# Layer-norm tokens and the residual base moved from VectorE to ScalarE in a fused graph and expert kernel

## The chip, the cores and the metric

One core of one Trainium2 chip runs the whole kernel. The metric is the device time of one launch in microseconds (us). The kernel before takes 2203.59 us, the median of three runs (2200.36 to 2206.17).

## What is computed

Twelve and a half thousand nodes with 256 features each go through a graph layer and then through a layer of eight experts, each with a residual:

```python
x = x + relu((segment_sum(LN(x)[src], dst) + LN(x)) @ weight1)   # 200,000 edges
t = LN(x)                                                        # tokens
probs = softmax(t @ router_w.T); rw, re = top_k(probs, 2); rw /= rw.sum()
moe = t + sum_e combine[:, e] * (gelu(t @ w1[e] + b1[e]) @ w2[e] + b2[e])
out = x + moe
```

LN(x) is (x - mean) / sqrt(var + 1e-5) over the 256 features of a node. The edges are sorted by destination. The output of a node is x + t + its experts' sum, so the kernel starts its expert sum from `base = x + t`.

## The kernel before, in words

First a table of the normalized features, split in two halves of fp16, is written to DRAM. Then the edges are worked through in 392 groups of 512, in 49 iterations of 8 groups (slots). For each group GpSimd issues 4 gathers (line 361, `pool.indirect_dma_start`, 1568 in all); each fetches 128 table rows by the indices in the tile `idx`. A group has its own slot of the buffer `rows`, and there are 8 slots. Before GpSimd gathers into a slot again it waits for the slot's index load (SyncE, line 323) and for `slot_free`, which TensorE counts up once it is past that slot. VectorE makes one-hot matrices of the destinations (line 498, `scalar_tensor_tensor` on `node_row` and `dst_f`, both in SBUF), and TensorE multiplies them with the gathered rows (line 764), which sums the edges of a destination tile in PSUM. A finished tile of 128 nodes is reduced by VectorE (line 529) and stored to DRAM by SyncE.

The expert work is laid between the groups. A unit m works on a pair of node tiles (2 x 128 rows). It has eight parts u = 0 to 7, one after each group of an iteration. In each part TensorE makes the hidden layer of expert u (line 793) and then the output of expert u-1 (line 809). ScalarE applies gelu with the bias to both halves of the hidden layer (line 961) and rounds the result into `hid_hi` (line 966). VectorE forms the remainder `hid_lo` (line 601) and adds the output of expert u-2 to the sum (line 617). In the same unit the front of the next pair is prepared: VectorE adds the nodes' own rows to the edge sums (line 633, part 0, both inputs in SBUF), TensorE transposes and multiplies them (lines 821 and 830), VectorE adds x (line 641, part 3, into `x1`) and takes mean and variance (lines 645 and 649, into `mv`), and from there 1/sqrt(var) in small Newton steps (lines 224 to 230, into `rstd`, parts 4 to 6). In part 6 it writes the normalized tokens `normed` (line 660). At the head of part 7 TensorE transposes them (line 852), ahead of the hidden layer of expert 7. ScalarE then rounds the transposed tokens into `tok_hi` (line 959), VectorE makes `tok_lo` (line 688), and at the end of part 7 VectorE writes `base` (line 693), which the sum starts from in part 2 of the next unit. SyncE loads the next x into `x1` after `base_ready`.

All order comes from semaphores and from each engine's own program order. The 49 pairs need 49 units with a front and one without. 48 of the units run in iterations 1 to 48, beside gathers. The last unit with a front, the unit without one and one last addition run after the last gather, alone.

Of the kernel before, what the change touches and what calls it, by code (L numbers as in the profile page):

```python
# [31 lines left out]
ACT = mybir.ActivationFunctionType  # L32
# [4 lines left out]
D = 256  # L37
HALVES = D // P
NODES, EDGES, EXPERTS = 12500, 200000, 8
# [28 lines left out]
def build(nc, x, src, dst, group_max, gw, router_t, w1, b1, w2, b2, out):  # L68
# [7 lines left out]
    with ExitStack() as stack:  # L76
        def sbuf(name, cols, dtype=F32, parts=P):
            return stack.enter_context(nc.sbuf_tensor(name, [parts, cols], dtype))
# [4 lines left out]
        def sem(name):  # L83
            return stack.enter_context(nc.semaphore(name))
# [21 lines left out]
        x1, self_rows = sbuf("x1", D2), sbuf("self_rows", 2 * D2, F16)  # L106
        base = sbuf("base", D2)
# [2 lines left out]
        acc, acc_out = sbuf("acc", D2), sbuf("acc_out", D2)  # L110
        stats, mv = sbuf("stats", 6 * LN_TILES), sbuf("mv", 4)
        half, work, rstd = sbuf("half", 2), sbuf("work", 2), sbuf("rstd", 2)
        ln_mv, ln_rstd, ln_nmr = (sbuf(n, 2 * LN_BUFFERS * LN_TILES) for n in ("ln_mv", "ln_rstd", "ln_nmr"))
        ln_half, ln_work = sbuf("ln_half", LN_TILES), sbuf("ln_work", LN_TILES)
        logit = sbuf("logit", 2 * EXPERTS)
# [17 lines left out]
        at = SLOTS * CHUNKS * D  # L133
# [31 lines left out]
        agg_ready, agg_added, agg_sum, agg_t = sem("agg_loaded"), sem("self_rows_added"), sem("agg_transposed_sum"), sem("agg_transposed")  # L165
        gnn_done, front, normed_ready, base_ready = (sem(n) for n in (
            "graph_product_done", "front_vector_step", "tokens_normed", "base_ready"))
        tok_t, tok_hi_ready, tok_lo_ready = sem("tokens_transposed"), sem("token_hi_ready"), sem("token_lo_ready")
        logits_done, route = sem("logits_done"), sem("route_vector_step")
        lead_ready, tanh_ready = sem("lead_ready"), sem("tanh_of_lead_ready")  # L170
# [203 lines left out]
        def _(v):  # L374
# [229 lines left out]
            def add_output(m, u):  # L604

                e = (u - 2) % EXPERTS
                v.wait_ge(y_done, m * EXPERTS + u + 1)
                v.wait_ge(y_added, m * EXPERTS + u + 2)
                if u == 6:
                    v.wait_ge(bias_added, m + 1)  # L610
                if e == EXPERTS - 1:
                    v.wait_ge(stored, m * 16 + 16)
                so_far = base if e == 0 else acc
                into = acc_out if e == EXPERTS - 1 else acc
                for h in (0, 1):
                    at = slice(h * D, (h + 1) * D)
                    ins = v.scalar_tensor_tensor(into[:, at], ps_y[e & 1][:, at],
                                                 comb[:, h * EXPERTS + e:h * EXPERTS + e + 1], so_far[:, at],
                                                 ALU.mult, ALU.add)
                ins.then_inc(y_added, 1)  # L620
# [33 lines left out]
                inverse_sqrt(v, v.wait_ge, rstd[:, :], mv[:, 1:4:2], half[:, :], work[:, :],  # L654
                             front, m * FRONT_STEPS + 3, steps=steps)

            def normalize(m):
                for h in (0, 1):
                    at = slice(h * D, (h + 1) * D)
                    ins = v.tensor_scalar(normed[:, at], x1[:, at], mv[:, 2 * h:2 * h + 1], rstd[:, h:h + 1],  # L660
                                          ALU.subtract, ALU.mult)
                ins.then_inc(normed_ready, 1)

            def part(m, u, has_front=True):

                if u == 0 and has_front:
                    add_self(m)
                if u == 1:
                    read_logits(m)
                if u == 2:  # L670
                    combine_weights(m)
                if u == 3 and has_front:
                    residual(m)
                if u == 6 and has_front:
                    scale(m, range(9, SQRT_STEPS))
                    normalize(m)
                add_output(m, u)
                if u == 1:
                    top_experts(m)
                if u == 4:  # L680
                    if has_front:
                        scale(m, range(0, 5))
                if u == 5:
                    if has_front:
                        scale(m, range(5, 9))
                if u == EXPERTS - 1 and has_front:
                    v.wait_ge(tok_hi_ready, m + 1)
                    v.tensor_tensor(tok_lo[:, :], ps_t[:, :], tok_hi[:, :].bitcast(F32),
                                    ALU.subtract).then_inc(tok_lo_ready, 1)
                hid_low(m, u)  # L690
                if u == EXPERTS - 1 and has_front:
                    v.wait_ge(normed_ready, m + 1)
                    v.tensor_tensor(base[:, :], x1[:, :], normed, ALU.add).then_inc(base_ready, 1)
                if u == 5:
                    add_bias(m)

# [214 lines left out]
        def _(act):  # L911
# [35 lines left out]
            wait_table(act)  # L947
            act.wait_ge(ready, 1)

            def unit(m, has_front=True):  # L950
                for e in range(EXPERTS):
                    if e == 4:
                        act.wait_ge(comb_td, m + 1)
                        act.activation(comb_t[:, :], ps_t[0:EXPERTS, 0:P2], ACT.Copy).then_inc(comb_tr, 1)
                    act.wait_ge(h_done, m * EXPERTS + e + 1)
                    at = (e & 1) * D2
                    if e == EXPERTS - 1 and has_front:
                        act.wait_ge(tok_t, m + 1)
                        act.activation(tok_hi[:, :], ps_t[:, :], ACT.Copy).then_inc(tok_hi_ready, 1)
                    for f in range(HALVES):  # L960
                        g = act.activation(ps_h[e & 1][:, f * P2:(f + 1) * P2],  # L961
                                           ps_h[e & 1][:, f * P2:(f + 1) * P2], ACT.Gelu,
                                           bias=b1_sb[:, e * HALVES + f:e * HALVES + f + 1])
                    g.then_inc(gel_ready, 1)
                    act.wait_ge(gel_ready, m * EXPERTS + e + 1)
                    act.activation(hid_hi[:, at:at + D2], ps_h[e & 1][:, :], ACT.Copy).then_inc(hid_hi_ready, 1)  # L966
                    if e == 1:
                        act.wait_ge(lead_ready, m + 1)
                        act.activation(tanh[:, :], lead[:, :], ACT.Tanh, scale=0.5).then_inc(tanh_ready, 1)
                    if e == 1 and has_front:  # L970
                        act.wait_ge(agg_sum, m + 2)
                        act.activation(agg, ps_t[:, :], ACT.Copy, scale=1.0 / FSCALE).then_inc(agg_t, 1)
                    if e == 2:
                        store_result(m)

            def store_result(m):

                act.wait_ge(y_added, m * EXPERTS + 4)
                act.dma_start(out[last_row_pair(UNITS - m)].rearrange("(h p) d -> p h d", p=P),
                              by_half(acc_out[:, :])).then_inc(stored, 16)  # L980
# [43 lines left out]
```

## Time and profile before

| | us |
|---|---|
| median of the runs | 2203.59 |
| the profiled execution's own time | 2201.15 |
| its span, first to last instruction | 2199.3 |
| TensorE matmul busy | 1916.7 (87%) |
| VectorE busy | 1580.0 (72%) |
| ScalarE busy | 723.4 (33%) |
| GpSimd busy | 1545.3 (70%) |
| mean granted TensorE clock | 0.973 |

Busy time leaves out register, branch, semaphore and DMA-issuing instructions. A busy TensorE is not one at its peak, since matmuls are pipelined. Which engine sets the time can't be read from these shares: GpSimd has one of the lowest.

### The profile page before, as it was taken

To read this page: it belongs to the slowest core of one execution; us is meant where nothing else is said; L and a number is where in the kernel's file an instruction comes from. 1 tells how busy PE (TensorE), PEld (TensorE's weight loads), DVE (VectorE), ACT (ScalarE), POOL (GpSimd) and SP (SyncE) were. 2 spreads that over 40 slices of the span, in tenths; PEclk is the share of its full clock that TensorE was granted. 3 is DMA by queue.
4 is the path that set the end of the run, shared out by engine and by line. 5 is a ranking of instruction groups with operands and counts; after the bars stand their busy time and mean duration, and the time that the engine had idled before them with its cause. 6 is when DMAs were issued, how large, how long until landed. Compare 5 with 4: busy or idle time off the path is not lost.

```text
span 2199.3 us, 53689 instructions
## 1 busy us (share of the span) xinstructions
PE 1916.7 (87%) x13064; PEld 1597.6 (73%) x13065; DVE 1580.0 (72%) x4196; ACT 723.4 (33%) x1514; POOL 1545.3 (70%) x1577
## 2 busy tenths in 40 slices
PE   0049999999999999999999999999999899899999
PEld 0018777877777777777787777777777777777778
DVE  9837777777777777777777767767667667666666
ACT  6713232323332332333232332333232333232334
POOL 0077777777777777777777777777777777777750
PEclk9999999999999999999999999999999999999999
DMA  6664454454444444544544444444444444444430
GB/s 251 244 193 139 135 144 139 133 143 136 137 140 137 137 140 136 140 134 133 144 134 134 140 134 133 135 135 132 132 132 129 134 130 131 131 129 127 129 107 16
DMA packets 210243, 304.67 MB, mean 139 GB/s; under 512 B 88376, under 2 KB 155968, under 8 KB 209984
## 3 DMA queue, kind: packets, MB, share of 16 engines
q0 software_dynamic: 75264, 205.62, 33.2%
q1 hardware_dynamic: 118832, 70.63, 11.0%
q10 hardware_dynamic: 15888, 26.22, 3.3%
q14 instruction: 250, 2.05, 0.3%
q8 instruction: 9, 0.15, 0.0%
HBM read 263.27 MB, written 39.06 MB: 137 GB/s over the span
## 4 chain that ended last, share of the span: by engine, by line
POOL 68%; issue 24%; DVE 3%; PE 2%; POOLq 1%; ACT 1%; DMA 1%; DVEq 0%; SPq 0%; ACTq 0%
POOL arena L361 68%; DVE stats L417 1%; POOLq L353 1%; PE ps_y_odd L809 1%; PE ps_h_odd L793 0%; PE ps_h_even L793 0%; ACT arena L921 0%; PE ps_y_even L809 0%; DVE ln_mv L430 0%; DVE ln_work L229 0%; DVE ln_work L228 0%; DVE ln_rstd L230 0%; POOLq L367 0%; DMA feature_table<-arena 0%; DMA arena<-edge_sums 0%
## 5 line engine op out<-in xcount | busy, mean ns | idle before, releaser
L361 POOL DMA_INDIRECT arena<-feature_table,idx x1568 | 1544.4, 985 | 584.9 <-issue 477.5
L764 PE MATMUL sums<-arena,onehot 128*128 128x512 f16 x1960 | 519.5, 396 | 159.2 <-DVE onehot L498 104.4
L498 DVE SCALAR_TENSOR_TENSOR onehot<-node_row,tile_base,dst_f 128x512 f16 x491 | 359.8, 749 | 225.1 <-issue 199.2
L764 PEld LDWEIGHTS sums<-arena,onehot 128*128 x1960 | 185.2, 99 | 356.5 <-issue 228.2
L961 ACT ACTIVATE ps_h_odd<-ps_h_odd,b_sb 128x256 f32<-128x256 f32 x400 | 161.8, 444 | 695.1 <-PE ps_h_odd L793 685.0
L961 ACT ACTIVATE ps_h_even<-ps_h_even,b_sb 128x256 f32<-128x256 f32 x400 | 162.2, 444 | 497.7 <-PE ps_h_even L793 497.7
L601 DVE TENSOR_TENSOR hid_lo<-ps_h_odd,hid_hi 128x512 fp32r<-128x512 f32 x200 | 138.1, 690 | 120.4 <-ACT hid_hi L966 117.9
L793 PE MATMUL ps_h_odd<-tok_hi,w_hi 128*128 128x256 f32 x800 | 201.6, 335 | 0.3 <-issue 0.3
L793 PE MATMUL ps_h_even<-tok_hi,w_hi 128*128 128x256 f32 x800 | 192.6, 322 | 7.8 <-issue 5.8
L793 PEld LDWEIGHTS ps_h_even<-tok_hi,w_hi 128*128 128x128 f32 x800 | 132.8, 191 | 57.8 <-issue 39.8
L793 PE MATMUL ps_h_odd<-tok_lo,w_hi 128*128 128x256 f32 x800 | 169.7, 295 | 0.0
L601 DVE TENSOR_TENSOR hid_lo<-ps_h_even,hid_hi 128x512 fp32r<-128x512 f32 x200 | 136.8, 684 | 44.7 <-ACT hid_hi L966 43.4
L793 PE MATMUL ps_h_odd<-tok_hi,w_lo 128*128 128x256 f32 x800 | 168.9, 294 | 0.0
L793 PEld LDWEIGHTS ps_h_odd<-tok_hi,w_hi 128*128 128x128 f32 x800 | 141.6, 205 | 34.2 <-issue 19.1
L809 PE MATMUL ps_y_even<-w_hi,hid_hi 128*128 128x256 f32 x800 | 164.4, 287 | 0.8 <-DVE hid_lo L601 0.4
L809 PE MATMUL ps_y_odd<-w_hi,hid_hi 128*128 128x256 f32 x804 | 161.5, 282 | 0.8 <-DVE hid_lo L601 0.8
L793 PE MATMUL ps_h_even<-tok_lo,w_hi 128*128 128x256 f32 x800 | 161.7, 284 | 0.0
L793 PE MATMUL ps_h_even<-tok_hi,w_lo 128*128 128x256 f32 x800 | 161.6, 283 | 0.0
L809 PE MATMUL ps_y_even<-w_lo,hid_hi 128*128 128x256 f32 x800 | 161.1, 283 | 0.0
L809 PE MATMUL ps_y_odd<-w_hi,hid_lo 128*128 128x256 f32 x804 | 160.7, 281 | 0.0
L809 PE MATMUL ps_y_odd<-w_lo,hid_hi 128*128 128x256 f32 x804 | 160.5, 281 | 0.0
L809 PE MATMUL ps_y_even<-w_hi,hid_lo 128*128 128x256 f32 x800 | 160.4, 282 | 0.0
(125 smaller groups left out, 3278.2 us busy)
## 6 DMA issues: line engine op xcount, KB each, us to landing
arena<-feature_table,idx POOLq DMA_INDIRECT x1568
out<-acc_out ACTq DMA_DIRECT2D x51, 256.0 KB
arena<-in_x SPq DMA_DIRECT2D x14, 896.0 KB, 5.8
feature_table<-arena ACTq DMA_DIRECT2D x14, 896.0 KB, 3.9
edge_sums<-arena SPq DMA_DIRECT2D x98, 128.0 KB
self_rows<-feature_table SPq DMA_DIRECT2D x49, 256.0 KB
arena<-edge_sums SPq DMA_DIRECT2D x49, 256.0 KB
x<-in_x SPq DMA_DIRECT2D x49, 256.0 KB
```

Source lines behind the costliest of these rows:

```text
L353: pool.sem_inc(pool_passed, 1)
L361: pool.indirect_dma_start(rows[:, c * 2 * D:(c + 1) * 2 * D], None, table, bass.IndirectOffsetOnAxis(ap=idx[:, c:c + 1], axis=0)).then_inc ...
L417: ins = v.bn_stats(stats[:, 6 * t:6 * t + 6], ln_x[k][:, t * D:(t + 1) * D])
L498: v.scalar_tensor_tensor(onehot[:, bass.ds(at, CHUNKS * P)].rearrange("p (c n) -> p c n", n=P), node_row[:, :].unsqueeze(1).to_broadcast([ ...
L601: v.tensor_tensor(hid_lo[:, at], ps_h[e & 1][:, :], hid_hi[:, at].bitcast(F32), ALU.subtract).then_inc(hid_lo_ready, 1)
L764: mm = pe.matmul(sums[:, bass.ds(b, 2 * D)], onehot[:, bass.ds(a + j * P, P)], rows[:, c * 2 * D:(c + 1) * 2 * D], start=(first and j == 0 ...
L793: mm = pe.matmul(ps_h[e & 1][:, f * P2:(f + 1) * P2], w[:, wcol(e, k, f):wcol(e, k, f) + P], t[:, k * P2:(k + 1) * P2], start=(n == 0), st ...
L809: mm = pe.matmul(ps_y[e & 1][:, h * D:(h + 1) * D], t[:, at:at + P], w[:, wcol(e, k):wcol(e, k) + D], start=(n == 0), stop=(n == 3 * HALVE ...
L961: g = act.activation(ps_h[e & 1][:, f * P2:(f + 1) * P2], ps_h[e & 1][:, f * P2:(f + 1) * P2], ACT.Gelu, bias=b1_sb[:, e * HALVES + f:e * ...
```

## The change

VectorE no longer writes `normed` (two `tensor_scalar` of 128x256 per unit) or `base` (one `tensor_tensor` of 128x512). In their place it makes, in part 6, two tiny tiles of 128x2: `rstd_up` = rstd + 1 and `shift` = -mean * rstd, and counts up a new semaphore `scaled`. ScalarE forms from `x1`, with scale and bias per row, `normed` = x1 * rstd + shift at the head of its expert 7, and `base` = x1 * (rstd + 1) + shift after its `hid_hi` of expert 7: four activations of 128x256 per unit. VectorE waits for `base_ready` before it starts a sum from `base`.

```diff
+        shift, rstd_up = sbuf("shift", 2), sbuf("rstd_up", 2)
...
+        scaled = sem("token_scales_ready")
...
                 if e == EXPERTS - 1:
                     v.wait_ge(stored, m * 16 + 16)
+                if e == 0:
+                    v.wait_ge(base_ready, m + 1)
...
-            def normalize(m):
-                for h in (0, 1):
-                    at = slice(h * D, (h + 1) * D)
-                    ins = v.tensor_scalar(normed[:, at], x1[:, at], mv[:, 2 * h:2 * h + 1], rstd[:, h:h + 1],
-                                          ALU.subtract, ALU.mult)
-                ins.then_inc(normed_ready, 1)
+            def scales(m):
+                v.tensor_scalar(rstd_up[:, :], rstd[:, :], 1.0, None, ALU.add)
+                v.scalar_tensor_tensor(shift[:, :], mv[:, 0:4:2], -1.0, rstd[:, :],
+                                       ALU.mult, ALU.mult).then_inc(scaled, 1)
...
                 if u == 6 and has_front:
                     scale(m, range(9, SQRT_STEPS))
-                    normalize(m)
+                    scales(m)
                 add_output(m, u)
...
                 hid_low(m, u)
-                if u == EXPERTS - 1 and has_front:
-                    v.wait_ge(normed_ready, m + 1)
-                    v.tensor_tensor(base[:, :], x1[:, :], normed, ALU.add).then_inc(base_ready, 1)
...
+            def affine(into, scale):
+                for h in (0, 1):
+                    at = slice(h * D, (h + 1) * D)
+                    ins = act.activation(into[:, at], x1[:, at], ACT.Identity,
+                                         bias=shift[:, h:h + 1], scale=scale[:, h:h + 1])
+                return ins
+
             def unit(m, has_front=True):
                 for e in range(EXPERTS):
+                    if e == EXPERTS - 1 and has_front:
+                        act.wait_ge(scaled, m + 1)
+                        affine(normed, rstd).then_inc(normed_ready, 1)
...
                     if e == 2:
                         store_result(m)
+                    if e == EXPERTS - 1 and has_front:
+                        affine(base, rstd_up).then_inc(base_ready, 1)
```

## Rows read from the trace of the kernel before

**Rows 1.** The page: span, and busy time of TensorE and GpSimd.
```profile
span 2199.3 us, 53689 instructions
...
PE 1916.7 (87%) x13064; PEld 1597.6 (73%) x13065; DVE 1580.0 (72%) x4196; ACT 723.4 (33%) x1514; POOL 1545.3 (70%) x1577
```

**Rows 2.** The page: the chain that ended last, by engine.
```profile
POOL 68%; issue 24%; DVE 3%; PE 2%; POOLq 1%; ACT 1%; DMA 1%; DVEq 0%; SPq 0%; ACTq 0%
```

**Rows 3.** Groups by line and form: busy us, mean ns | idle before, what ended it.
```profile
L361 POOL DMA_INDIRECT arena<-feature_table,idx x1568 | 1544.4, 985 | 584.9 <-issue 477.5 <-DMA feature_table<-arena 107.4
...
L498 DVE SCALAR_TENSOR_TENSOR onehot<-node_row,tile_base,dst_f 128x512 f16 x491 | 359.8, 749 | 225.1 <-issue 199.2 <-PE sums L764 11.1 <-PE sums L745 2.4
...
L633 DVE TENSOR_TENSOR arena<-arena,self_rows 128x512 f32<-128x512 f32 x98 | 67.5, 689 | 2.7 <-DMA arena<-edge_sums 1.0
...
L660 DVE TENSOR_SCALAR arena<-x,mv,rstd 128x256 f32<-128x256 f32 x98 | 37.6, 424 | 1.8
...
L693 DVE TENSOR_TENSOR base<-x,arena 128x512 f32<-128x512 f32 x49 | 33.5, 683 | 0.0
...
L230 DVE SCALAR_TENSOR_TENSOR rstd<-work,rstd 128x2 f32<-128x2 f32 x147 | 23.2, 158 | 3.4
```

**Rows 4.** The chain in order of time, where it leaves GpSimd.
```profile
2129.65 3.05 DMA arena<-feature_table,idx
```

**Rows 5.** Line 361 alone: duration in ns, minimum/median/maximum.
```profile
L361 POOL DMA_INDIRECT arena<-feature_table,idx x1568: 942/946/2159, 109.0 to 2129.7; - x196
```

**Rows 6.** Timeline (start us, us): gathers stretched beside line 693, first and last.
```profile
244.79 0.68 DVE L693 TENSOR_TENSOR base<-x,arena 128x512 f32<-128x512 f32 x1
...
245.26 1.03 POOL L361 DMA_INDIRECT arena<-feature_table,idx  x1 [0.30 <-issue]
...
2097.34 0.68 DVE L693 TENSOR_TENSOR base<-x,arena 128x512 f32<-128x512 f32 x1
...
2097.69 1.15 POOL L361 DMA_INDIRECT arena<-feature_table,idx  x1 [0.30 <-issue]
```

**Rows 7.** Timeline: gathers not stretched beside line 693 and beside line 660.
```profile
364.81 0.74 DVE L660 TENSOR_SCALAR arena<-x,mv,rstd 128x256 f32<-128x256 f32 x2
...
364.82 0.94 POOL L361 DMA_INDIRECT arena<-feature_table,idx  x1 [0.30 <-issue]
...
1110.73 0.95 POOL L361 DMA_INDIRECT arena<-feature_table,idx  x1 [0.30 <-issue]
...
1110.78 0.68 DVE L693 TENSOR_TENSOR base<-x,arena 128x512 f32<-128x512 f32 x1
```

**Rows 8.** Timeline of the last unit with a front, after the last gather.
```profile
2163.55 0.74 DVE L660 TENSOR_SCALAR arena<-x,mv,rstd 128x256 f32<-128x256 f32 x2
...
2163.92 0.60 ACT L966 ACTIVATE hid_hi<-ps_h_even 128x512 fp32r<-128x512 f32 x1
...
2164.34 0.66 PE L852 MATMUL ps_t<-ident,arena 128*128 128x128 f32 x4
...
2167.80 0.60 ACT L966 ACTIVATE hid_hi<-ps_h_odd 128x512 fp32r<-128x512 f32 x1
...
2169.59 0.45 ACT L961 ACTIVATE ps_h_even<-ps_h_even,b_sb 128x256 f32<-128x256 f32 x1 [1.18 <-PE ps_h_even L793]
```

**Rows 9.** Timeline of ScalarE in the table stage: two Identity activations in a row.
```profile
99.47 1.08 ACT L921 ACTIVATE arena<-arena,ln_nmr,ln_rstd 128x256 f32<-128x256 f32 x2
```

**Rows 10.** Timeline of a unit that runs beside gathers.
```profile
1186.31 0.60 ACT L966 ACTIVATE hid_hi<-ps_h_even 128x512 fp32r<-128x512 f32 x1
...
1187.55 0.60 PE L852 MATMUL ps_t<-ident,arena 128*128 128x128 f32 x4
```

**Rows 11.** Busy time by stretch: stretch, length, PE, PEld, DVE, ACT, POOL, clock, DMA.
```profile
330.00:730.00 400.00, 376.88 (x2584) 312.43 (x2583) 301.42 (x761) 123.61 (x270) 306.17 (x309) 0.98 0.49 139
```

**Rows 12.** Waits (us in total, times, longest): TensorE's edge sums for VectorE.
```profile
PE sums L764 <- DVE onehot L498: 104.4, 52, 9.0
```

**Rows 13.** Timeline: VectorE's next instruction after line 693 in a unit.
```profile
1033.84 0.75 DVE L498 SCALAR_TENSOR_TENSOR onehot<-node_row,tile_base,dst_f 128x512 f16 x1 [4.45 <-issue]
```

## The prediction, made before the change was run

> **What bounds the kernel now.** The busy shares mislead here: TensorE is busy for 1916.7 us and GpSimd for 1545.3 [rows 1]. So I read the chain that ended last first, and it gives GpSimd 68% and "issue" 24% [rows 2]. The groups by line say why: 1568 gathers of line 361 take 1544.4 us, 985 ns each, and of the idle time before them 477.5 us ended by "issue", which is 0.30 us before each gather, and 107.4 us is the table stage ahead of the first one [rows 3]. No gather ever waited for a slot or for an index. GpSimd walks from 109.0 to 2130.8 us without a break, one gather each 1.29 us. The rest is a tail: the last gather starts at 2129.65 and lands 3.05 us later [rows 4], and then TensorE works two units alone to the end, 2199.3 - 2130.8 = 68.5 us. So only three things count: how long a gather lasts, whether GpSimd is ever held, and the length of the tail. VectorE's load as such is worth nothing.
>
> **The gathers have a part that VectorE sets.** Their median is 946 ns and their mean 985 [rows 3, 5], so there is a stretch of 1544.4 - 1568 x 0.946 = 61.1 us, 2.8% of the span. I laid each stretched gather over VectorE's timeline. A stretched one ran beside an instruction with both tensors in SBUF that had begun before the gather: line 498, 633 or 693. The gather is longer by what was left of that instruction about 0.125 us after the gather began. At 244.79 `base` is written until 245.47 and the gather that begins at 245.26 takes 1.03 us. At 2097.34 it is written until 2098.02, and the gather of 2097.69 takes 1.15 [rows 6]. Where the instruction begins just after the gather, nothing happens [rows 7], as for the gather of 1110.73 and the addition of 1110.78. Line 693 stretched 17 gathers in its 49 units (the first and the last are in rows 6), by 6.6 us together. Line 660 (normalize) has one tensor in SBUF and two scalars; no gather beside it was longer than the median by more than noise, as at 364.81 [rows 7]. Neither was any beside lines with a PSUM input, or beside ScalarE alone.
>
> **The change, part by part.** All sums are made against the profiled execution, 2201.15 us (span 2199.3 and 1.85 around it), which lies 2.44 us below the median of 2203.59; I add these 2.44 at the end.
>
> 1. Two `tensor_scalar` per unit go (98 x 424 ns, 37.6 us of VectorE [rows 3]). They stretch no gather, so GpSimd gets nothing: 0. Their cost was hidden behind the gathers. They also were never late: in the last unit they end at 2164.29, when TensorE's transposes start at 2164.34 [rows 8].
>
> 2. The `base` addition goes (49 x 683 ns, 33.5 us [rows 3]). Here GpSimd gains. By what I counted, 6.6 us. By the mean of all instructions of its kind it would be less: 61.1 us over 491 + 98 + 49 = 638 instructions [rows 3] is 0.096 us each, times 49 is 4.7 us. Whether a gather begins inside one is a matter of phase, so another run draws another number. I take the middle, -5.6 us; the ends are -4.7 and -6.6.
>
> 3. Two 128x2 instructions on VectorE per unit (near the 158 ns of line 230 [rows 3]) replace them in part 6. They have begun and ended too quickly to be in a gather's way: instructions of this length stretched none. On VectorE 0.74 us becomes about 0.35, off the path: 0.
>
> 4. ScalarE makes `normed` at the head of expert 7, that is behind its own `hid_hi` of expert 6. Two such Identity activations in a row take 1.08 us [rows 9]. In the last unit `hid_hi` ends at 2163.92 + 0.60 = 2164.52; with 0.04 between instructions `normed` is ready at 2165.64, and with some 0.05 to TensorE the transposes begin at 2165.7 in place of 2164.34 [rows 8]. TensorE has nothing else queued that could go ahead (the hidden layer of expert 7 stands behind the transposes), and from there to the end it is the chain: +1.4 us, once. From below, 0 would need TensorE to be late by itself, and rows 8 exclude that; from above, 1.4 + 0.2 for slower handovers.
>
> 5. In the 48 units beside gathers the same happens in a weaker form. At 1186.31 + 0.60 = 1186.91 `hid_hi` ends, `normed` would be ready at 1188.03, and TensorE began its transposes at 1187.55 [rows 10]: a stall of about 0.5 us. In 33 of the 49 units the transposes begin under 1.2 us after `hid_hi`, so some 16 us of stalls. They lie beside gathers. GpSimd has 8 slots, 8 x 5.2 = 41 us of work, as distance, and TensorE was never more than 13 us behind a gather's issue after the first iteration. TensorE's spare is 400 - 376.88 = 23 us in 400 where it is most loaded [rows 11], 2.4 us per unit, against at most 1.4 lost. Against the loss stands that VectorE ends its iteration 0.6 us earlier without line 693, and TensorE's edge sums wait for a one-hot 52 times, 104.4 us [rows 12]. Taken at 0. If the cover were gone it would cost 16 us; at the end of the gathers TensorE waits for the last rows, so nothing is carried into the tail.
>
> 6. `base` on ScalarE stands behind `hid_hi` of expert 7 and ahead of the gelu of expert 0. In the last unit that gap is 2169.59 - 2168.40 = 1.18 us [rows 8], and 1.08 + 0.04 fits in it: 0, at worst +0.1, and then the remainder of expert 0 still has over 1 us before TensorE needs it. `base_ready` comes 1.1 us after `hid_hi` where it came 1.3 us after, so SyncE's load of the next x, and its index loads queued behind that wait, are not later. VectorE's new wait for `base_ready` stands in part 2, some 10 us after `base` is written; the additions and one-hots queued behind it do not feel it: 0. `scaled` is counted before `hid_hi` of expert 6 ends (normalize began 0.5 us or more before that in every unit), so ScalarE's new wait is free, and the gelu of expert 7 queued behind it stands behind the transposes anyhow.
>
> 7. Everything on VectorE after part 6 moves by 0.4 to 0.6 us against the gathers. The other 54.5 us of stretch (61.1 - 6.6) is drawn anew by phase. Nothing excludes either sign. The three runs shown spread over -3.2 to +2.6 us of their median with nothing changed, and I take +-3 for this, 0 as the value.
>
> Sum: 2201.15 - 5.6 + 1.4 = 2196.95, and with 2.44 on top **2199.4 us**, 0.19% below the median before. Between 2195 and 2203.5 with the ends of terms 2, 4 and 7.
>
> **A rule against the trace.** The gathers' stretch beside two SBUF inputs is what line 693 shows [rows 6]; line 660 shows none [rows 7]. The Trainium skill, page "SBUF — State Buffer", section "Who interferes with whom", agrees that a VectorE instruction with two SBUF inputs contends with GpSimd's reads, but it adds, as an inference, that a `tensor_tensor` does not hold up descriptor generation, while a `tensor_scalar` in a 2-port mode holds the shared pair for the whole instruction. By that inference term 2 would be 0 and a gain would come from term 1. The rows say the reverse, and I go by the rows.
>
> **Rivals.**
> - *The stretch is only handed on.* Without `base` another two-input instruction meets the gathers instead: the one-hot of part 7 or 0, or line 633. For it: phases are loose, and 54.5 us of stretch remain for it. Against it: VectorE has no work to put in the time that `base` leaves; it sat idle for 4.45 us after it [rows 13]. Then only the tail counts: 2203.59 + 1.4 = 2205.0.
> - *Normalize was the one in the way.* The stretch that I put to line 693 is not its own, and the 98 instructions of line 660 cost the gathers what their kind does, 98 x 0.096 = 9.4 us: 2203.59 - 9.4 + 1.4 = 2195.6. Rows 6 and 7 speak against it. The page of the Trainium skill named above, "SBUF — State Buffer", "Who interferes with whom", would have it so.
> - *The shift of VectorE helps by more.* The instructions of parts 7 and 0 move out of the gathers' way. Two-input instructions there cost some 14 us now, next to `base`; a third less is 5 us: 2194.5.
> - *TensorE takes over.* The wait for ScalarE at the transposes becomes a bound. Its price is at most 49 x 1.4 = 67 us, and half of that, 33 us, gives 2231. It decides once the stall is above TensorE's spare of 2.4 us per unit, or TensorE falls 7 slots behind, some 36 us, so that `slot_free` holds GpSimd. Rows 11 speak against it.
>
> **How the numbers follow.** Forecast 2199.4: 0.61. Handed on, 2205.0: 0.18. Normalize in the way, 2195.6: 0.03. Helps more, 2194.5: 0.12. TensorE takes over, 2231: 0.06. The range from 2192.5 to 2207.5 takes in the first four with 2 to 3 us around them and leaves out the last and some edges. What a measurement can tell from no change is about 0.3%, 6.6 us: faster means below 2197.0, slower above 2210.2. Faster: 0.12 from the forecast's lower part and nearly all of the two cases near 2195, 0.25. Slower: the last case and an edge of the second, 0.07. Same: 0.68.
>
> **What would show it.** In the changed profile line 361 should be busy about 5.6 us less than 1544.4, with the median still 946 ns, and no gather's idle time ended by anything but "issue". In the last unit the transposes should start 1.1 to 1.2 us after `hid_hi` of expert 6 ends; before they started 0.18 us ahead of its end. The tail from the last gather's end should be 68.5 + 1.4 = 69.9 us. ScalarE should gain 196 activations of 128x256 and no table load. I am wrong if line 361 waits for TensorE, if its busy time does not fall, or if the gelu of expert 0 starts late and TensorE waits for `hid_lo` after it.

## The result and the profile after

| | before | after |
|---|---|---|
| median of the runs, us | 2205.35 (6 runs) | 2195.24 (6 runs) |
| ratio of the runs, 95% interval | | 0.9958 (0.9943 to 0.9972) |
| profiled execution's span, us | 2199.3 | 2196.3 |

The changed kernel is faster by 0.42%, 9 us. A second measurement on another chip, among the experiments below, gave 0.9974 (0.9963 to 0.9985), 0.26%. Both intervals hold the values from 0.9963 to 0.9972, and where one number is needed I take the middle of the two ratios, 0.9966 or 7.5 us. The forecast was 4.2 us.

The profiled execution of the changed kernel was the slowest of its six (2198.1 us), while the one of the kernel before (2201.15 us) lies near the fastest of that kernel's runs (2200.36). The two spans alone would show 3 us.

The page's span and busy line, and the chain by engine; they answer to [rows 1, 2]:

```profile
span 2196.3 us, 53886 instructions
...
PE 1922.2 (88%) x13064; PEld 1600.1 (73%) x13065; DVE 1529.0 (70%) x4147; ACT 819.1 (37%) x1710; POOL 1541.5 (70%) x1577
...
PE 43%; POOL 28%; issue 18%; ACT 5%; DVE 4%; DVEq 1%; DMA 0%; POOLq 0%; ACTq 0%
```

VectorE lost 51 us of busy time, ScalarE gained 96, and GpSimd lost 3.8. The chain looks quite different: TensorE now leads it. That deserves care, and the next view tells how much it means.

Groups by line and form (busy us, mean ns | idle before, what ended it), as [rows 3], and line 363, which is line 361 of the kernel before, alone (minimum/median/maximum ns), as [rows 5]:

```profile
L363 POOL DMA_INDIRECT arena<-feature_table,idx x1568 | 1540.6, 982 | 584.9 <-issue 468.9 <-DMA feature_table<-arena 107.4 <-PE sums L763 7.3
...
L952 ACT ACTIVATE base<-x,shift,rstd_up 128x256 f32<-128x256 f32 x98 | 52.9, 589 | 0.0
L952 ACT ACTIVATE arena<-x,shift,rstd 128x256 f32<-128x256 f32 x98 | 52.9, 589 | 0.0
L662 DVE TENSOR_SCALAR rstd_up<-rstd 128x2 f32<-128x2 f32 x49 | 12.3, 252 | 1.7
L663 DVE SCALAR_TENSOR_TENSOR shift<-mv,rstd 128x2 f32<-128x2 f32 x49 | 9.7, 199 | 0.0
...
L363 POOL DMA_INDIRECT arena<-feature_table,idx x1568: 942/946/2159, 108.9 to 2126.0; - x196
```

The idle time before the gathers is the same 584.9 us as before. 7.3 us of it now carry TensorE's name, 24 gaps of 0.3 us, and the longest gap of all is 0.32 us. So no gather starts later for it: a slot's semaphore happened to be counted within one of the usual gaps, and the chain then follows that semaphore over to TensorE. The chain's share of TensorE is a warning about the distance between the two, and no time was lost there. The prediction had named "line 361 waits for TensorE" as a sign of being wrong; the label has come, and the wait has not. The gathers' median is unchanged at 946 ns, and they take 1540.6 in place of 1544.4 us.

The last unit with a front, ScalarE's and TensorE's timeline, as [rows 8]:

```profile
2159.64 0.60 ACT L975 ACTIVATE hid_hi<-ps_h_even 128x512 fp32r<-128x512 f32 x1
2160.14 1.08 ACT L952 ACTIVATE arena<-x,shift,rstd 128x256 f32<-128x256 f32 x2
...
2161.27 0.66 PE L851 MATMUL ps_t<-ident,arena 128*128 128x128 f32 x4 [1.08 <-ACT arena L952]
...
2164.73 0.60 ACT L975 ACTIVATE hid_hi<-ps_h_odd 128x512 fp32r<-128x512 f32 x1
2165.22 1.08 ACT L952 ACTIVATE base<-x,shift,rstd_up 128x256 f32<-128x256 f32 x2
```

`hid_hi` ends at 2160.24 and the transposes begin 1.03 us after it, where they began 0.18 us ahead of it: 1.2 us are lost there, and TensorE's idle time of 1.08 us is put down to ScalarE. Two activations take 1.08 us, as read from the table stage. ScalarE begins them 0.1 us before the one ahead has ended.

TensorE's load in the busiest stretch (the columns of [rows 11]), and SyncE's longest wait:

```profile
330.00:730.00 400.00, 377.00 (x2551) 310.89 (x2552) 287.82 (x740) 140.43 (x304) 304.93 (x313) 0.97 0.49 138
...
SPq L270 <- DVE arena L531: 722.9, 97, 17.5
```

TensorE is as busy as before. But it runs further behind. I set each group's first matmul against the issue of its last gather, over all 392 groups: after the first iteration the largest distance grew from 12.9 to 22.0 us. SyncE's wait for a finished tile grew with it, from 465 to 723 us, and delays no gather: the gaps before them are as before. A slot is used again after 41 us, and it is counted free at the first matmul of the group behind it, so some 7 slots, 36 us, are the distance at which GpSimd would be held.

### The profile page after: what moved, and what is told of

Its sections match the earlier page's. It is cut to its first block, busy times and chain, and to the rows that moved or that the text cites. A ratio compares the mean times of both kernels' runs of the same rounds, so it can differ in the third digit from the quotient of the medians.

```text
span 2196.3 us, 53886 instructions
## 1 busy us (share of the span) xinstructions
PE 1922.2 (88%) x13064; PEld 1600.1 (73%) x13065; DVE 1529.0 (70%) x4147; ACT 819.1 (37%) x1710; POOL 1541.5 (70%) x1577
## 3 DMA queue, kind: packets, MB, share of 16 engines
q1 hardware_dynamic: 118832, 70.63, 11.1%
## 4 chain that ended last, share of the span: by engine, by line
PE 43%; POOL 28%; issue 18%; ACT 5%; DVE 4%; DVEq 1%; DMA 0%; POOLq 0%; ACTq 0%
POOL arena L363 28%; PE sums L763 11%; PE ps_h_odd L792 9%; PE ps_y_even L808 6%; PE ps_h_even L792 6%; PE ps_y_odd L808 5%; PE ps_g L829 2%; PE ps_g L873 1%; DVE stats L419 1%; ACT arena L952 1%; DVE onehot L500 1%; ACT ps_h_odd L970 1%; ACT hid_hi L975 1%; PE ps_t L851 1%; ACT tok_hi L968 1%
## 5 line engine op out<-in xcount | busy, mean ns | idle before, releaser
L363 POOL DMA_INDIRECT arena<-feature_table,idx x1568 | 1540.6, 982 | 584.9 <-issue 468.9
L792 PE MATMUL ps_h_odd<-tok_hi,w_hi 128*128 128x256 f32 x800 | 206.1, 341 | 0.3 <-issue 0.3
L792 PEld LDWEIGHTS ps_h_even<-tok_hi,w_hi 128*128 128x128 f32 x800 | 133.1, 190 | 56.7 <-issue 37.6
L792 PEld LDWEIGHTS ps_h_odd<-tok_hi,w_hi 128*128 128x128 f32 x800 | 145.1, 208 | 33.7 <-issue 18.2
```

Of the source, the lines that this page charges most:

```text
L363: pool.indirect_dma_start(rows[:, c * 2 * D:(c + 1) * 2 * D], None, table, bass.IndirectOffsetOnAxis(ap=idx[:, c:c + 1], axis=0)).then_inc ...
L792: mm = pe.matmul(ps_h[e & 1][:, f * P2:(f + 1) * P2], w[:, wcol(e, k, f):wcol(e, k, f) + P], t[:, k * P2:(k + 1) * P2], start=(n == 0), st ...
```

## An account that every span has to meet

A profiled span is the sum of five parts: the table stage before the first gather (109.0 us), the gaps between gathers (477.5), 1568 gathers at 0.946 (1483.3), the stretch of the gathers above that, and the tail after the last one. For the kernel before: 109.0 + 477.5 + 1483.3 + 61.1 + 68.5 = 2199.4. The first three are constants as long as GpSimd is not held. Each stretched gather was put to the VectorE instruction that was under way when it began. Fourteen profiles of eleven kernels were read so:

| kernel | span | stretch | of it one-hots | own rows (line 633) | base or added line | tail | largest distance of TensorE |
|---|---|---|---|---|---|---|---|
| before | 2199.3 | 61.1 | 47.6 | 5.3 | 6.6 (17 gathers) | 68.5 | 12.9 |
| before, 2nd | 2202.5 | 64.7 | 50.7 | 5.7 | 7.1 (19) | 68.2 | 13.9 |
| before, 3rd | 2205.7 | 67.7 | 50.0 | 7.9 | 7.3 (20) | 68.4 | 13.0 |
| after | 2196.3 | 57.2 | 51.9 | 3.9 | - | 69.3 | 22.0 |
| after, 2nd | 2194.8 | 55.2 | 49.1 | 4.7 | - | 69.8 | 20.3 |
| base only on ScalarE | 2198.4 | 60.1 | 52.6 | 6.1 | - | 68.6 | 18.4 |
| normed only on ScalarE | 2207.1 | 68.1 | 50.4 | 4.9 | 11.4 (35) | 69.2 | 15.2 |
| after + two SBUF inputs | 2205.2 | 66.2 | 49.3 | 5.3 | 9.8 (33) | 69.2 | 17.8 |
| after + one input in PSUM | 2196.0 | 56.7 | 51.5 | 3.4 | 0.0 (0) | 69.4 | 18.9 |
| after + one SBUF input | 2201.1 | 61.5 | 54.6 | 3.4 | 1.9 (27) | 69.9 | 15.2 |
| before + a second addition | 2211.6 | 73.8 | 55.7 | 3.7 | 13.4 (39) | 68.0 | 13.8 |
| base only, half of the one-hots split | 2176.8 | 38.7 | 23.8 | 11.6 | - | 68.3 | 9.1 |
| base only, all one-hots split | 2184.6 | 18.8 | 2.5 | 11.1 | - | 77.3 | 33.0 |
| after, all one-hots split | 2207.2 | 19.0 | 1.6 | 9.7 | - | 85.8 | 33.7 |

Except in the last two, the gaps are 477.4 to 477.6 us and every span is the sum to 0.5 us. Each row is one execution. The stretch that the columns leave out is 1 to 3 us in most rows, mostly two or three gathers beside line 511 in the first iterations, which also has two SBUF inputs; with all one-hots split it is 5 to 8 us.

The price of one line is not its own alone. Line 633 is the same instruction in all rows and cost 3.4 to 7.9 us with whole one-hots, and 9.7 to 11.6 us once one-hots were split and VectorE's instructions lay elsewhere against the gathers.

## The experiments

### Each half of the change alone

The edits are shown against the changed kernel, except where another is named. Base only on ScalarE:

```diff
+            def normalize(m):
+                for h in (0, 1):
...
                 if u == 6 and has_front:
                     scale(m, range(9, SQRT_STEPS))
+                    normalize(m)
                     scales(m)
...
-                        affine(normed, rstd).then_inc(normed_ready, 1)
```

> Only base goes to ScalarE; VectorE keeps normalize and makes shift and rstd_up beside it. Theory (the two-SBUF-input base addition stretched the gathers): the whole gain of the change and no wait of TensorE for ScalarE at the transposes, so 9 to 11 us below the kernel before (ratio 0.995 to 0.996), the tail back at 68.5 us, TensorE at most 13 us behind the gathers as in the kernel before. Rival (normalize was in the gathers' way): about the kernel before, within 2 us. Rival (a less loaded VectorE is what helps): less than half of the gain.

Measured: ratio 0.9966 (0.9956 to 0.9976), 7.5 us faster, median 2197.4 us. The whole gain of the change lies in this half, a little under the 9 to 11 us expected. The tail is back at 68.6 us. TensorE's distance did not go back to 13 us but to 18.4: more than half of what the change added to it is there without `normed` on ScalarE. What opens it is not shown. The gathers of this profile had 60.1 us of stretch against 61.1 before, so they were hardly faster, and the mean granted clock was 0.966 against 0.973.

Normed only on ScalarE:

```diff
-                if e == 0:
-                    v.wait_ge(base_ready, m + 1)
...
-                v.tensor_scalar(rstd_up[:, :], rstd[:, :], 1.0, None, ALU.add)
...
+                if u == EXPERTS - 1 and has_front:
+                    v.wait_ge(normed_ready, m + 1)
+                    v.tensor_tensor(base[:, :], x1[:, :], normed, ALU.add).then_inc(base_ready, 1)
...
-                    if e == EXPERTS - 1 and has_front:
-                        affine(base, rstd_up).then_inc(base_ready, 1)
```

> Only normed goes to ScalarE; the base addition stays on VectorE. Theory: nothing for the gathers, and the tail is longer by 1.2 us: 1 to 2 us above the kernel before, with the stretch of the gathers within 3 us of 61. TensorE falls some 20 us behind the gathers in the middle, as in the changed kernel. Rival (normalize was in the way): 8 us or more below the kernel before.

Measured: 1.0006 (0.9992 to 1.0021), 1.3 us slower by the ratio, within the noise of no change; the tail is 0.7 us longer. So taking normalize off VectorE gives nothing, as forecast, and the rival in which it was in the gathers' way falls. The stretch was outside what I expected: base met 35 gathers in 49 units here, in place of 17 to 20, and cost 11.4 us. The profiled execution was one of the slowest of its eleven (2208.91 us, median 2206.1), so the 11.4 us may be at the high end for this kernel. TensorE's distance of 15.2 us was also less than the 20 that I expected. The number of meetings is taken up below.

### What it is in the base addition that costs time

Three kernels put a line back where VectorE wrote base, on top of the changed kernel. It writes `dump`, a new tile that nobody reads. `gw_sb` is a constant in SBUF, `ps_g` lies in PSUM.

```diff
                 hid_low(m, u)
+                if u == EXPERTS - 1 and has_front:
+                    v.tensor_tensor(dump[:, :], gw_sb[:, :], gw_sb[:, :], ALU.add)   # two SBUF inputs
+                    v.tensor_tensor(dump[:, :], gw_sb[:, :], ps_g[:, :], ALU.add)    # one of them in PSUM
+                    v.tensor_scalar(dump[:, :], gw_sb[:, :], 1.0, None, ALU.mult)    # one SBUF input
```

(one of the three lines in each)

> The changed kernel, and at the place where VectorE made base a 128x512 addition of two SBUF inputs into a tile that nobody reads. Theory: the gain is gone, 1 us above to 2 us below the kernel before, 8 to 10 above the changed kernel; 15 to 20 gathers stretched beside the added line. Rival (the stretch is redrawn at random and has nothing to do with base): within 3 us of the changed kernel.

> As the run with two SBUF inputs, but one input of the added addition lies in PSUM; it takes as long. Theory (the second SBUF input is what counts, not VectorE's time): as the changed kernel, within 2 us, and no gather stretched beside the added line. Rival (VectorE's load counts, or what follows it is late): the gain is gone as with two SBUF inputs.

> The changed kernel, and at the place where VectorE made base a tensor_scalar of 128x512 from one SBUF tile into a tile that nobody reads. Theory (a second SBUF tensor is what stretches gathers, as line 660 stretched none): as the changed kernel, within 2 us, no gather stretched beside the added line; the added line itself may last longer where it meets a gather. Rival (an instruction with one SBUF input in a 2-port mode holds the gathers as well, as the Trainium skill has it, page SBUF — State Buffer, section Who interferes with whom): gathers stretched beside the added line, 4 us or more above the changed kernel.

Measured, as ratios to the kernel before: two SBUF inputs 1.0016 (1.0003 to 1.0028), one in PSUM 0.9978 (0.9967 to 0.9989), one SBUF input 0.9974 (0.9965 to 0.9983). The first two ran on the same chip and their intervals are apart. The second and third lie 1 to 3 us above the changed kernel, and their intervals overlap with its own. One pair of lines from each timeline shows the same meeting (start us, us). Two SBUF inputs:

```profile
372.40 0.68 DVE L695 TENSOR_TENSOR dump<-gw_sb 128x512 f32<-128x512 f32 x1
372.61 1.30 POOL L364 DMA_INDIRECT arena<-feature_table,idx  x1 [0.30 <-issue]
```

One input in PSUM:

```profile
330.85 0.68 DVE L695 TENSOR_TENSOR dump<-gw_sb,ps_g 128x512 f32<-128x512 f32 x1
331.07 0.95 POOL L364 DMA_INDIRECT arena<-feature_table,idx  x1 [0.30 <-issue]
```

One SBUF input:

```profile
415.35 0.42 DVE L695 TENSOR_SCALAR dump<-gw_sb 128x512 f32<-128x512 f32 x1
415.57 1.01 POOL L364 DMA_INDIRECT arena<-feature_table,idx  x1 [0.30 <-issue]
```

In each, the gather begins 0.21 to 0.22 us after the line. It takes 1.30 us beside two SBUF inputs, 0.95 beside the same addition with one in PSUM, and 1.01 beside the copy. Over the whole run, 33 gathers met the two-input line early enough and lost 9.8 us. 33 met the line with the PSUM input and lost 0.03 us together. The two lines take 0.68 us each and stand in the same place, so neither VectorE's time nor the place sets the price: with one operand in PSUM the addition holds nothing.

Three expectations of the two-input run missed. It was to lie from 1 us above to 2 us below the kernel before, and it was 3.5 us slower (0.7 to 6.2); it was to lie 8 to 10 us above the changed kernel and lies 9 above it by one of that kernel's two ratios and 13 by the other; and it met 33 gathers in place of 15 to 20.

The copy with one SBUF input also holds gathers, 27 of them, 1.9 us in all, where I had expected none. It holds them by the same measure as the two-input line. The copy above runs until 415.77, which is 0.07 us more than 0.125 us after the gather's start, and the gather is 0.07 us longer. The earliest meeting shows it at a larger size, where the line has 0.19 us left at that point and the gather lasts 0.19 us more than 0.946:

```profile
2096.97 0.41 DVE L695 TENSOR_SCALAR dump<-gw_sb 128x512 f32<-128x512 f32 x1
...
2097.06 1.14 POOL L364 DMA_INDIRECT arena<-feature_table,idx  x1 [0.30 <-issue]
```

All 27 agree with this to 0.01 us, as the 33 of the two-input line do. So the mean price is small (0.07 us for 0.30) because the copy ends sooner, 0.42 us for 0.68, and most gathers met it 0.2 us after its start. The rival was right in its mechanism and wrong in its price: the time is that of the changed kernel.

Line 660 has one SBUF tensor too, and the kernel before does not show what it can do. In its first profile no gather began between 0.03 and 0.26 us after the start of one of its instructions, and those that began later found at most 0.13 us left. In the kernel with half of the one-hots split (below) it is line 676, and gathers met it at other points. The 8 that began up to 0.13 us after its start, with more than 0.3 us of it left, were not held; the 11 that began 0.15 to 0.22 us after it were, by 0.06 to 0.16 us, one of them here:

```profile
1946.66 0.74 DVE L676 TENSOR_SCALAR arena<-x,mv,rstd 128x256 f32<-128x256 f32 x2
...
1947.14 1.11 POOL L363 DMA_INDIRECT arena<-feature_table,idx  x1 [0.30 <-issue]
```

The rule of the Trainium skill, page "SBUF — State Buffer", section "Who interferes with whom", that a VectorE instruction contends with GpSimd's reads through its second SBUF input, agrees with the first two runs. Its rule that a VectorE instruction in a 2-port mode, which it says `tensor_scalar` can enter, holds GpSimd until it is over agrees with the copy. Its inference that a `tensor_tensor` does not delay descriptor generation does not fit these gathers, 33 of which lost 9.8 us.

### The addition twice

The kernel before, with the two-input line ahead of its base addition (the edit is against the kernel before):

```diff
                     v.wait_ge(normed_ready, m + 1)
+                    v.tensor_tensor(dump[:, :], gw_sb[:, :], gw_sb[:, :], ALU.add)
                     v.tensor_tensor(base[:, :], x1[:, :], normed, ALU.add).then_inc(base_ready, 1)
```

> The kernel before with a second 128x512 addition of two SBUF inputs just ahead of the base addition. Theory (each such addition costs the gathers 0.2 us on average, as 35 hits and 11.4 us in 49 units showed with only normed moved): 8 to 13 us above the kernel before. Rival (price of 0.1 us each, as in the profile of the kernel before): 4 to 6 us. Rival (no price): within 2 us.

Measured: 1.0050 (1.0033 to 1.0067), 11 us slower. The two additions met 39 gathers and cost 13.4 us in place of 7. Another 5 to 8 us fell on the one-hots, 55.7 us against 47.6 to 50.7, and line 633 gave some 2.6 back. The total was as expected. Only part of it is the price of the added line itself.

### The two kernels again

> The kernel before, profiled a second time. Theory (the first profile drew few gathers beside base: 17 and 6.6 us): the sum of times is again 109.0 + 477.5 + 1483.3 + stretch + tail of 68.5 us, with a stretch of 61 to 68 us, of which 6 to 11 beside base. Rival (the price of base is the same in every execution, and the rest of the gain has another source): 6 to 7 us beside base and 16 to 18 gathers.

> The kernel before, profiled a third time, as the second. The two together tell how much of the stretch is drawn anew in each execution.

> The changed kernel again, on the chip of these runs: 2194 to 2198 us, the stretch of its gathers 52 to 60 us, tail 69.3 us, TensorE 18 to 23 us behind the gathers at most.

The groups by line of the second and the third profile of the kernel before:

```profile
L361 POOL DMA_INDIRECT arena<-feature_table,idx x1568 | 1548.0, 987 | 584.8 <-issue 477.1 <-DMA feature_table<-arena 107.4 <-DMA idx<-in_src 0.3
```

```profile
L361 POOL DMA_INDIRECT arena<-feature_table,idx x1568 | 1551.0, 989 | 584.8 <-issue 477.4 <-DMA feature_table<-arena 107.4
```

The same line of the second profile of the changed kernel:

```profile
L363 POOL DMA_INDIRECT arena<-feature_table,idx x1568 | 1538.5, 981 | 585.0 <-issue 467.8 <-DMA feature_table<-arena 107.4 <-PE sums L763 8.8
```

Single executions of the kernel before took 2204.37 and 2207.65 us, and their gathers 1548.0 and 1551.0 us, against 1544.4 in 2201.15 [rows 3]. The differences in time, 3.2 and 6.5 us, are the differences in stretch, 3.6 and 6.6. So what differs between executions of this kernel is mainly the stretch, and the profile that I predicted from had the least of it. Base was the steady part: 6.6, 7.1 and 7.3 us. The rival that gives base the same price each time comes close. The changed kernel took 2197.25 us in its second measurement, with a stretch of 55.2 us.

Means over the profiles: stretch 64.5 us before and 56.2 after, 8.3 us less. 7.0 of them are base, 2.0 are line 633 (6.3 to 4.3), the one-hots took back 1.1, and 0.4 have no name. With 1.2 us more of tail that is 7.1 us net, and the ratios say 7.5. Three profiles and two are few, and only the 7.0 of base are much larger than what differs between executions of one kernel.

### Does the same cure work on the one-hots?

They carry some 50 us of stretch, on 491 instructions with two SBUF inputs. Four `tensor_scalar` with two scalars per row need only `node_row` as a tensor. First on the changed kernel, then with only base on ScalarE, and there also for the groups of every second slot (odd u) alone:

```diff
-                v.scalar_tensor_tensor(
-                    onehot[:, bass.ds(at, CHUNKS * P)].rearrange("p (c n) -> p c n", n=P),
-                    node_row[:, :].unsqueeze(1).to_broadcast([P, CHUNKS, P]),
-                    tile_base[:, bass.ds(i, 1)],
-                    dst_f[:, bass.ds(group * CHUNKS, CHUNKS)].unsqueeze(2).to_broadcast([P, CHUNKS, P]),
-                    ALU.add, ALU.is_equal).then_inc(onehot_ready, 1)
+                for c in range(CHUNKS):
+                    ins = v.tensor_scalar(onehot[:, bass.ds(at + c * P, P)], node_row[:, :],
+                                          tile_base[:, bass.ds(i, 1)], dst_f[:, bass.ds(group * CHUNKS + c, 1)],
+                                          ALU.add, ALU.is_equal)
+                ins.then_inc(onehot_ready, 1)
```

> The changed kernel with each one-hot made by four tensor_scalar of 128x128 with two per-row scalars in place of one instruction with two SBUF tensors. Theory: the one-hots' 50 us of stretch go, and GpSimd alone would give 2145 us; TensorE was 22 us behind the gathers already, so it becomes the bound for part of that: 2150 to 2185 us. Rival (instructions with one SBUF tensor hold gathers too): the stretch stays above 40 us, and the time within 10 us of the changed kernel or above it, since VectorE does more.

> Only base on ScalarE, and all one-hots made by four tensor_scalar each. With normed on ScalarE as well this gave 2204 us, TensorE 34 us behind the gathers and a tail of 85.8 us. Theory (the waits at the transposes cost TensorE some 0.5 us per unit, 25 us in all, once it is the bound): 2180 to 2195 us, the tail under 80 us. Rival (VectorE, now with four instructions per one-hot, is what holds TensorE): within 5 us of 2204.

> Only base on ScalarE, and the one-hots of half of the slots made by four tensor_scalar each, which stretched nearly no gather, so half of their 50 us go from GpSimd. Theory (GpSimd is the bound as long as TensorE stays under 35 us behind, and TensorE has no wait at the transposes here): 20 to 25 us less on GpSimd, of which TensorE gives 5 to 20 in the time: 2178 to 2192 us. Rival (TensorE is the bound as soon as GpSimd gains anything): 2195 us or more, with a longer tail.

All split on the changed kernel: 2204.22 us, 1.0007 (0.9994 to 1.0019). The gathers and one-hots by line, and what GpSimd waited for:

```profile
L363 POOL DMA_INDIRECT arena<-feature_table,idx x1568 | 1502.3, 958 | 617.6 <-issue 470.0 <-DMA feature_table<-arena 107.5 <-PE sums L762 37.4
L501 DVE TENSOR_SCALAR onehot<-node_row,tile_base,dst_f 128x128 f16 x1964 | 491.6, 334 | 249.9 <-issue 212.2 <-PE sums L762 19.8 <-PE sums L743 2.4
...
POOL arena L363 <- PE sums L762: 37.4, 70, 2.8
...
PE ps_t L850 <- ACT arena L951: 13.9, 39, 1.1
```

The stretch is down to 19 us, 38 less, as the theory has it. The split one-hots are no exception to what the copy showed: in the next kernel 53 gathers were held beside one. But each instruction takes only 0.33 us, and it held none by more than 0.07 us. The time is 7 us above the changed kernel, so the rest of my expectation was wrong. TensorE falls 33.7 us behind, 7 slots run full, and now GpSimd is held: gaps of up to 2.8 us, 510.1 us of them in all in place of 477.5. And since TensorE never catches up, the tail is 85.8 us. This is the rival in which TensorE takes over, one step further on.

All split with only base on ScalarE: 2186.34 us, 0.9919 (0.9904 to 0.9933), tail 77.3 us:

```profile
L363 POOL DMA_INDIRECT arena<-feature_table,idx x1568 | 1502.1, 958 | 603.6 <-issue 458.9 <-DMA feature_table<-arena 107.4 <-PE sums L770 34.9
```

The gathers are the same to 0.2 us. The kernel is 18 us faster than its twin, which differs only in who writes `normed`. That is 0.4 us in each of 49 units, near what the waits at the transposes were expected to cost once TensorE is the bound. The record does not show that they are all of it. TensorE stood idle for 13.9 us before its transposes in the twin, put down to ScalarE's line, and it was also busy for 12.1 us more (1928.0 against 1915.9) at a lower mean granted clock, 0.964 against 0.968. The two kernels also ran on different chips. In the changed kernel the waits are free because GpSimd has more work.

Half split with only base on ScalarE: **2180.05 us, 0.9887 (0.9872 to 0.9903)**, 25 us below the kernel before, the fastest of all (four runs).

```profile
span 2176.8 us, 55362 instructions
...
POOL 65%; issue 24%; PE 4%; DVE 3%; DMA 2%; POOLq 1%; ACT 1%; DVEq 0%; SPq 0%; ACTq 0%
...
L363 POOL DMA_INDIRECT arena<-feature_table,idx x1568 | 1522.0, 971 | 584.9 <-issue 476.9 <-DMA feature_table<-arena 107.4 <-DMA idx<-in_src 0.3
```

The chain is GpSimd's again and no gap is longer than usual. The stretch is 38.7 us and the tail 68.3, and the stretch makes up its gain: 64.5 - 38.7 = 25.8, and the tail is that of the kernel before. I had reckoned with more loss on TensorE's side. Its distance is only 9.1 us here, less than in any other kernel. Why it is so small was not tried. One thing beside the edit differs: the mean granted clock was 0.984 in this profile and 0.982 to 0.986 in all four runs, where the other profiles have 0.964 to 0.973. So it stays open how much of TensorE's slack comes from there, and whether this kernel would be as fast at a clock of 0.97.

## Why the prediction was right, and where it was not

- *GpSimd is the bound, VectorE's load is worth nothing, the stretch is what VectorE sets.* Shown. The account meets every span, and the two-input addition and its twin with an operand in PSUM tell the cause.
- *Term 1, normalize: 0.* The number is shown by the run with only normed moved, 1.0006. **The reason was only half right.** I read from [rows 7] that an instruction with one SBUF tensor does not hold a gather. In the kernel before no gather began where line 660 could have held it; the copy held 27, and line 660 itself held 11 in the kernel with half of the one-hots split. That it costs nothing here is luck of phase. The rival with normalize in the way and the page behind it had more in them than I gave them.
- *Term 2, base: -5.6.* **This term was too small.** I counted 6.6 us and then averaged it down with 4.7, the mean of all two-input instructions. Three profiles give 6.6, 7.1 and 7.3. The mean over unlike places was no evidence on this one: the meetings are not evenly spread. In the kernel with only normed moved, the base addition begins 1.0 to 1.125 us after a gather's start in 28 of 49 units, just ahead of the next one, and meets 35. In the kernel before, 3 or 4 of its starts lie in that stretch, and it meets 17 to 20.
- *Term 3, small instructions: 0.* Right for the gathers. They are slower than I took (252 and 199 ns for 158), off the path.
- *Term 4, the tail: +1.4.* Measured 1.2. ScalarE starts an activation 0.1 us before the one ahead has ended, where I took 0.04 us after it.
- *Term 5, stalls beside gathers: 0, hidden.* Right. The cover was thinner than I thought: the distance went from 13 to 22 us of some 36. The run with all one-hots split shows it gone: moving `normed` costs 18 us there, where I had 16, though only 13.9 us of it are idle time put down to the wait.
- *Term 6, base on ScalarE and the new waits: 0.* Right. Base takes 1.08 us and GpSimd's gaps have not changed. SyncE waited longer for it, 12.5 us at most in place of 6.1, which delayed no gather.
- *Term 7, the rest of the stretch: 0, +-3.* Line 633 lost 2.0 us and the one-hots gained 1.1, so -0.9 over five profiles, well within the bounds.

So the forecast of 2199.4 stands against 2195.24 and 2197.25 measured. The time is inside the range, the direction is right, and the size was forecast at 0.19% where 0.26% and 0.42% were measured. The start was also off: the kernel before is at 2204 to 2205 us over its later runs, where three runs gave 2203.59. I held "within 0.3%" at 0.68 and "faster" at 0.25. The first measurement lies beyond that bound and the second within it, so too much of the chance stood on no change. Of the rivals, the handed-on stretch fell: the one-hots took over 1.1 us and not 7. The one with normalize fell for this kernel, with the reserve above. The one in which VectorE's shift helps by more gave 2194.5, nearest of all to the first measurement, but not by its mechanism: line 633 did lose a third of its stretch, and with the one-hots that makes 0.9 us in place of 5. The one where TensorE takes over was not this kernel but is its neighbour; its price of at most 49 x 1.4 us is 68.6 and not 67.

Left open: whether base alone is better than the whole change. It saves the 1.2 us in the tail, but its interval (0.9956 to 0.9976) covers the changed kernel's.

## What to carry to other kernels

Where a chain of gathers on GpSimd sets the time, look at the difference between their mean and their median, and lay the long ones over VectorE's timeline. VectorE instructions with two SBUF tensors are the first to move or to rewrite: to ScalarE, to an operand in PSUM, or to shorter instructions with one tensor and scalars. The last kind can hold a gather too, but little is left of each when the gather needs it. What counts is how much of an instruction is left 0.125 us after a gather's start, and where the two meet, so the sum of their durations is no measure of the gain; that an instruction met no gather in one kernel says nothing of the next. And check the distance of the engine that consumes: here 38 us taken from the gathers were worth nothing once TensorE had fallen 7 slots behind, while 26 us gave 25.

## What was not expected of the hardware

- A two-input VectorE instruction in SBUF that began before a gather held it until its own end (the gather was longer by what was left 0.125 us after its start), up to 0.52 us for the base addition; the same addition with one input in PSUM held none of 33.
- A 128x512 copy with one SBUF input (0.42 us) held 27 gathers by the same measure, 0.07 us each in the mean and 0.19 at most. 128x128 `tensor_scalar` one-hots, 1964 of them, cost the gathers 1.6 and 2.5 us in all.
- Two profiles of one kernel can differ by 6.6 us of stretch, and that difference is the difference in their times.
